# Joining a nonlocal attention and the expert dispatch behind it in one block of a two-layer kernel

**Profile.** How to read it: one execution, slowest core, us unless ns; L and a number is a source line. 1 busy time by engine, 2 the same in 40 slices (tenths; PEclk the granted TensorE clock), 3 DMA queues, 4 the chain that set the end, 5 groups by cost and what they waited for, 6 DMA issues and landing times. The chain is left out here.

```text
span 2454.3 us, 83832 instructions
## 1 busy us (share of the span) xinstructions
PE 2013.7 (82%) x28694; PEld 1525.1 (62%) x28695; DVE 2062.3 (84%) x3713; ACT 1732.3 (71%) x2708; POOL 757.8 (31%) x604
## 2 busy tenths in 40 slices
PE   6649999999999999999996307865897239999994
PEld 3326666666666666666665206642585239999992
DVE  5879999999999999999997756759698747777775
ACT  5569999999999999999994525536687435555551
POOL 3431333132313211122432363430264742222220
PEclk9869999999999999999998559986898569999995
DMA  2013232323232323222232234433111441111115
GB/s 82 1 33 92 72 91 72 91 72 92 71 92 70 91 72 86 77 83 80 78 104 74 81 128 125 117 107 123 37 68 61 152 133 52 48 49 47 47 45 212
DMA packets 285209, 202.98 MB, mean 83 GB/s; under 512 B 153395, under 2 KB 259846, under 8 KB 284870
## 3 DMA queue, kind: packets, MB, share of 16 engines
q1 hardware_dynamic: 271168, 163.57, 23.0%
q0 software_dynamic: 12960, 35.73, 3.9%
q10 hardware_dynamic: 998, 2.62, 0.3%
HBM read 68.98 MB, written 108.60 MB: 72 GB/s over the span
## 5 line engine op out<-in xcount | busy, mean ns | idle before, releaser
L595 DVE TENSOR_TENSOR plow<-prob 128x1024 f16<-128x1024 f32 (+1 forms) x1024 | 1127.1, 1171 | 3.7 <-ACT prob L506 3.7
L506 ACT ACTIVATE prob<-scores 128x1024 f32<-128x1024 f32 x1024 | 999.2, 1025 | 89.1 <-PE scores L638 59.0
L658 PEld LDWEIGHTS outp<-vs,prob 128*128 128x128 bf16 x7680 | 515.5, 98 | 280.4 <-issue 219.8
L658 PE MATMUL outp<-vs,prob 128*128 (+1 forms) x7680 | 603.7, 193 | 25.4 <-DVE plow L595 13.2
L638 PE MATMUL scores<-qT,kT 128*128 (+1 forms) x2048 | 610.7, 380 | 7.2 <-DMA kT<-shift_rows 2.7
L660 PE MATMUL outp<-vs,plow 128*128 (+1 forms) x7680 | 601.2, 193 | 0.0
L660 PEld LDWEIGHTS outp<-vs,plow 128*128 128x128 f16 x7680 | 502.8, 97 | 58.2
L448 POOL TENSOR_TENSOR osum<-osb 128x128 f32<-128x128 f32 x64 | 231.1, 3611 | 822.2 <-DVE rec L600 822.2
L1347 PE MATMUL m1eph<-m1exT,m1ew1c 128*128 128x128 f16 x3408 | 203.8, 220 | 0.3 <-ACT m1exT L1384 0.3
L1476 POOL DMA_INDIRECT expert_rows<-m1eyo,m1edest x71 | 107.6, 1516 | 303.3 <-DVE m1eyo L1448 274.2
L1347 PEld LDWEIGHTS m1eph<-m1exT,m1ew1c 128*128 128x128 f16 x3408 | 194.9, 98 | 1.0 <-ACT m1exT L1384 0.5
(11 more groups left out here) (393 smaller groups left out, 3340.4 us busy)
## 6 DMA issues: line engine op xcount, KB each, us to landing
sorted_rows<-zero SPq DMA_DIRECT2D x128, 522.0 KB, 4.7
staged<-qk SPq DMA_DIRECT2D x73, 128.0 KB, 2.3
m0exr<-sorted_rows SPq DMA_DIRECT2D x71, 130.5 KB
m1exr<-sorted_rows SPq DMA_DIRECT2D x71, 130.5 KB, 2.1
ls_got<-expert_rows SPq DMA_DIRECT2D x8, 1024.0 KB, 5.7
na_staged<-in_L_ffn_W_dram SPq DMA_DIRECT2D x16, 512.0 KB, 3.6
m1dstg<-in_L_ffn_W_dram SPq DMA_DIRECT2D x16, 512.0 KB, 4.4
m1cgot<-expert_rows SPq DMA_DIRECT2D x8, 1024.0 KB, 8.0
```

The source lines that it names most:

```text
L506: act.activation(prob[g % PBUF][:, :], scores[g % 2][:, :], ACT.Exp, scale=1.0 / (QK_SCALE * QK_SCALE)).then_inc(prob_ready, 1)
L595: dve.tensor_tensor(l[:, 0:n], p[:, 0:n], high(p)[:, 0:n], ALU.subtract).then_inc(low_ready, 1)
L658: pe.matmul(to, high(prob[g % PBUF])[:, cols], v, start=(g == 0 and i == 0 and j == 0), stop=False, skip_group_check=True)
```

**Starting point.**

| what | before |
| --- | --- |
| time, median of 3 | 2453.01 us (2451.53 to 2454.74) |
| profiled execution | 2456.01 us, span 2454.3 us |
| TensorE matmul busy | 2013.7 us (82%) |
| VectorE busy | 2062.3 us (84%) |
| ScalarE busy | 1732.3 us (71%) |
| GpSimd busy | 757.8 us (31%) |

**Task.**

```python
# layer 0
x = x + attention_8_heads(ln_c(x))            # x: (1, 256, 64, 64), 4096 tokens
t = tokens(x); t = t + moe_0(ln_t(t))         # 8 experts, top 2, hidden 256
# layer 1
x = x + nonlocal(ln_c(x))                     # theta, phi, g: 256 -> 128; phi and g of 2x2 max-pooled x
#   softmax(theta^T phi) (4096 x 1024) times g, image m3, then m4 = wz m3 + wz_b
t = tokens(x); t = t + moe_1(ln_t(t))
# moe_1: gate = xf @ Wg + bg; top 2 of 8, softmax of the two
#        h = gelu(xf @ W1[e] + b1[e]), hidden 1024; out += share * (h @ W2[e] + b2[e])
```

**Change tried.** Attention and dispatch become one function with one block, written out over ticks without a loop on the chip. In tick r, tile r is projected; a group of four tiles g gets its norm's scales at tick 4g+4, its rows at 4g+5 to 4g+8, its choice at 4g+8 and 4g+9, its slots at 4g+10, and its scatter from then on. `due` tells which group a step has in a tick. The norm's root is worked out by VectorE (a shift and three Newton steps) in place of ScalarE's table. ScalarE, not VectorE, writes the image m3. The bias of wz is two matmuls of one row, not an addition by GpSimd. The order on TensorE, ScalarE and GpSimd changes, too: before it was scores, turn, product with g, projection. The products' and the projection's outputs share one PSUM bank. w2's sixteen pieces come behind attention (from tick 32 on), since its room holds attention's operands until then. `layer1_start` puts its outputs in that room and splits the bias of wz along with the others. MoE 0's dispatch is not changed.

```diff
-def nonlocal_attention(nc, qh, ql, kh, kl, gh, gl, zw, zb_dram, ident32, tok, stats, w1_dram, w1):
+def nonlocal_and_dispatch(nc, qh, ql, kh, kl, gh, gl, zw, zb, prob, pth, ptl, tok, stats, consts, gate_dram, gate_bias_dram,
+                          w1_dram, b1_dram, w2_dram, w1, w2, b1t, weights, tile_expert, tile_row, tile_code, sorted_dram,
+                          ident32, ident16):
...
+        both = ps("both")
+        small = ps("small")
+        outp = both[:, 0:C1]
+        proj = both[:, C1:C1 + D]
...
+        tiles_of = lambda g: range(g * TG, g * TG + TG)
+        in_group = lambda g: slice(g * TG, g * TG + TG)
+        TICKS = range(NT + 7)
+        due = lambda r, i: (r - i) // TG if (r - i) % TG == 0 and 0 <= (r - i) // TG < NGR else None
...
+            def add(r):
+                dve.wait_ge(z_ready, r + 1)
+                dve.scalar_tensor_tensor(out=tok[:, r, :], in0=proj, scalar=1.0 / W_SCALE, in1=tok[:, r, :], op0=ALU.mult,
+                                         op1=ALU.add).then_inc(added, 1)
+                dve.wait_ge(added, r + 1)
+                dve.bn_stats(stats[:, r, :], tok[:, r, :]).then_inc(counted, 1)
+
+            def gather(r):
+                dve.wait_ge(counted, r + 1)
+                dve.bn_aggr(mv[:, r, :], stats[:, r, :]).then_inc(gathered, 1)
+
...
+            def scales(g):
+                c = in_group(g)
+                y, bits = rstd[:, c], rstd[:, c].bitcast(I32)
+                dve.wait_ge(gathered, TG * (g + 1))
+                link(dve.tensor_scalar(var[:, :], mv[:, c, 1], LN_T_EPS, None, ALU.add))
+                link(dve.tensor_scalar(shifted[:, :], var[:, :].bitcast(I32), 1, None, ALU.logical_shift_right))
+                link(dve.tensor_scalar(bits, shifted[:, :], -1.0, ROOT_MAGIC, ALU.mult, ALU.add))
+                link(dve.tensor_scalar(var[:, :], var[:, :], -0.5, None, ALU.mult))
...
+            def prepare(t):
+                row = halves[:, t % RING, :]
+                dve.wait_ge(xn_ready, t + 1)
+                if t >= RING:
+                    dve.wait_ge(sent[t % RING], 16 * TOP * (t // RING))
+                dve.tensor_copy(row[:, 0:D], xn[t % NX][:, :]).then_inc(row_high, 1)
+                dve.wait_ge(row_high, t + 1)
+                dve.tensor_tensor(row[:, D:2 * D], xn[t % NX][:, :], row[:, 0:D], ALU.subtract).then_inc(row_ready, 1)
+
...
+            for r in TICKS:
+                if r + LOOKED < NT:
+                    maxima(r + LOOKED)
+                if r < NT:
+                    add(r)
+                g = due(r, 10)
+                if g is not None:
+                    places(g)
+                g = due(r, 6)
+                if g is not None:
+                    prepare(TG * g)
+                g = due(r, 7)
+                if g is not None:
+                    prepare(TG * g + 2)
+                    prepare(TG * g + 3)
+                g = due(r, 8)
+                if g is not None:
+                    first_choice(g)
+                if r < NT:
+                    gather(r)
+                if r + 2 < NT:
+                    low(r + 2)
+                if r + 1 < NT:
+                    invert(r + 1)
+                g = due(r, 4)
+                if g is not None:
+                    scales(g)
+                g = due(r, 6)
+                if g is not None:
+                    prepare(TG * g + 1)
+                g = due(r, 9)
+                if g is not None:
+                    second_choice(g)
+                for i in range(w2_before(r - 1), w2_before(r)):
+                    w2_low(i)
+            marks["gap"] = link(dve.tensor_tensor(gap[:, :], best[:, 1, :], best[:, 0, :], ALU.subtract))
+            tables()
+            shares()
+            dve.wait_ge(w2_split, NW2)

+            def image(r):
+                act.wait_ge(o_ready, r + 1)
+                act.wait_ge(rec_ready, r + 1)
+                if r >= 2:
+                    act.wait_ge(halves_ready, r - 1)
+                act.activation(m3[r % 2][:, :], outp, ACT.Copy, scale=rec[r % 4][:, 0:1]).then_inc(m3_ready, 1)
+
+            def w1_to_high(r):
+                e, j, c = w1_part(r)
+                act.wait_ge(w1_in[j], 16 * e + 16)
+                if r >= 2:
+                    act.wait_ge(w1_split, r - 1)
+                act.activation(scaled_w1(r), staged[j][:, c], ACT.Copy, scale=W_SCALE)
+                act.activation(w1[:, e, 0, j, c], staged[j][:, c], ACT.Copy, scale=W_SCALE).then_inc(w1_high, 1)
+
+            def w2_to_high(i):
+                act.wait_ge(w2_in[i % 3], 16 * (i // 3 + 1))
+                act.wait_ge(z_ready, NT)
+                act.activation(w2_to(0, i), w2_wide(i), ACT.Copy, scale=W_SCALE).then_inc(w2_high, 1)
+
+            def normed(t):
+                act.wait_ge(scaled, t // TG + 1)
+                if t >= NX:
+                    act.wait_ge(row_ready, t - NX + 1)
+                act.activation(xn[t % NX][:, :], tok[:, t, :], ACT.Identity, bias=shift[:, t:t + 1],
+                               scale=rstd[:, t:t + 1]).then_inc(xn_ready, 1)
+
...
+            for r in TICKS:
+                if r < NT:
+                    image(r)
+                g = due(r, 7)
+                if g is not None:
+                    take(TG * g)
+                    take(TG * g + 1)
+                g = due(r, 8)
+                if g is not None:
+                    take(TG * g + 3)
+                if r + 2 < NT:
+                    high(r + 2)
+                g = due(r, 7)
+                if g is not None:
+                    take(TG * g + 2)
+                if r + LOOKED < NT:
+                    exps(r + LOOKED)
+                g = due(r, 5)
+                if g is not None:
+                    normed(TG * g)
+                    normed(TG * g + 1)
+                g = due(r, 6)
+                if g is not None:
+                    normed(TG * g + 2)
+                    normed(TG * g + 3)
+                g = due(r, 9)
+                if g is not None:
+                    tail(g)
+                if r < NT:
+                    w1_to_high(r)
+                for i in range(w2_before(r - 1), w2_before(r)):
+                    w2_to_high(i)
...
+            def turn(r):
+                pe.wait_ge(exp_ready, r + 1)
+                if r:
+                    pe.wait_ge(lo_ready, r)
...
+            def times_g(r):
+                pe.wait_ge(lo_ready, r + 1)
+                if r:
+                    pe.wait_ge(added, r)
...
+            def project(r):
+                pe.wait_ge(halves_ready, r + 1)
+                pe.matmul(proj, m3h[r % 2][:, :], zw[0], start=True, stop=False)
+                pe.matmul(proj, m3h[r % 2][:, :], zw[1], start=False, stop=False)
+                pe.matmul(proj, m3l[r % 2][:, :], zw[0], start=False, stop=False)
+                pe.matmul(proj, ones[0:1, :], zb[0], start=False, stop=False)
+                pe.matmul(proj, ones[0:1, :], zb[1], start=False, stop=True).then_inc(z_ready, 1)
+
...
+            for r in TICKS:
+                if r + LOOKED < NT:
+                    scores(r + LOOKED)
+                g = due(r, 10)
+                if g is not None:
+                    rank(g)
+                g = due(r, 7)
+                if g is not None:
+                    mult(TG * g)
+                    turn_row(TG * g + 1)
+                g = due(r, 8)
+                if g is not None:
+                    mult(TG * g + 3)
+                if r < NT:
+                    project(r)
+                if r + 2 < NT:
+                    turn(r + 2)
+                g = due(r, 7)
+                if g is not None:
+                    mult(TG * g + 1)
+                    turn_row(TG * g + 2)
+                if r + 1 < NT:
+                    times_g(r + 1)
+                g = due(r, 7)
+                if g is not None:
+                    mult(TG * g + 2)
+                    turn_row(TG * g + 3)
+                g = due(r, 6)
+                if g is not None:
+                    turn_row(TG * g)

+            def split(r):
+                pool.wait_ge(m3_ready, r + 1)
+                if r >= 2:
+                    pool.wait_ge(z_ready, r - 1)
+                pool.tensor_copy(m3h[r % 2][:, :], m3[r % 2][:, :]).then_inc(half_ready, 1)
                 pool.wait_ge(half_ready, r + 1)
+                pool.tensor_tensor(m3l[r % 2][:, :], m3[r % 2][:, :], m3h[r % 2][:, :], ALU.subtract).then_inc(halves_ready, 1)
+
+            def w1_low(r):
+                e, j, c = w1_part(r)
+                pool.wait_ge(w1_high, r + 1)
+                pool.tensor_tensor(w1[:, e, 1, j, c], scaled_w1(r), w1[:, e, 0, j, c], ALU.subtract).then_inc(w1_split, 1)
+
+            def send(t):
+                g = t // TG
+                if t % TG == 0:
+                    pool.wait_ge(slots_ready, g + 1)
+                    pool.wait_ge(tail_ready, g + 1)
+                for i in range(TOP):
```

(285 more changed lines are left out.)

240 lines of the change are left out of this document (139 added, 101 removed).

**Forecast.** The prediction took a loop through three engines, about 7.0 us per tile, as the bound: 241 us loop, 44 behind and 6 start make 291 against 241, so 2503 us; a quarter of the clock's 50 gives 2515 us, range 2455 to 2575.

**After the run.** Change in run time: +3.0%.

The changed kernel takes 2525.93 us (median of 8 runs, 2521.54 to 2531.67), beside 2453.9 us for the kernel before on the same chip: a ratio of 1.0297, 95% interval 1.0283 to 1.0311. It is slower by 72 us. The profiled span is 2523.6 us.

The account below looks back on a forecast made before the run.

Parts of the forecast that it names:

- The ring: Joint loop: low half, split, projection, turn, high part, exponentials, two w1 copies run in series, about 7.0 us per tile.
- What bounded the kernel before: Attention, about 121 us, bound by TensorE with VectorE close behind; MoE 1's dispatch, 118 us, no engine busy over 72.
- The dispatch's work in the loop: Joint loop: norms and takes that ScalarE adds on each group of four, about 0.8 us per tile.
- The sum: Whole change: 6 us start, 241 loop and 44 behind make 291 against 241, 2503 us; with the clock 2515.
- The stretch behind attention: Behind the joint loop: w2's sixteen pieces, some 2 us apart as before, and the tables, 44 us by estimate.
- The clock: Joint loop: a partly falling TensorE clock stretches turn and projection, adding up to 50 us; a quarter of that taken.
- The way to the other side: Joint loop: engines run ahead, only VectorE's sum counts, about 5.6 us a tile, 2442 us; chance of faster 0.14.
- start and loop: Joint stretch: 6 us of start, then about 32 x 7.0 + 17, so 241 us for the loop.

**Why the prediction was right.**

**The main cause is the order of the steps in a tick, not the work in it.** The forecast was that projecting tile r ahead of turning tile r+2 ties ScalarE's copies of w1, GpSimd's low half and split, TensorE's projection and turn, and ScalarE's high part and exponentials into one ring, some 7.0 us a tile where attention had taken 3.8. The ring is there, at 7.07 us in a light tick, one in which no dispatch work lies on it. With all dispatch work moved behind attention the light tick stayed at 7.07 us and the mean at 7.34 us, against 3.76 us before: the new order, with the image now on ScalarE, costs 3.58 us a tile, about 111 us over 31 ticks, with the low clock of some ticks in it. With the turn put ahead of the projection and nothing else changed, the kernel took 2492.16 us in place of 2525.93; with w1's low half put behind the split, 2503.89 us; with both changes, 2496.08 us. None of them adds or removes an instruction.

**How far the order goes.** With both changes the ticks ahead of the dispatch's first work took 4.94 us, so 2.1 of the 3.3 us by which the light tick had grown come from the order. The other 1.2 us belong to the rest of attention's new form: TensorE's product with g now waits, for instance, until VectorE has added the tile before (0.61 us in one such tick). No run isolates that. In the whole, about half of the excess came back, from 72 us to 37 with the turn ahead of the projection. With the ring open the dispatch's work costs about 2 us a tile (a mean tick of 6.98 us, beside 4.94 without it).

**What bounded the kernel before** was said to be TensorE in attention, with VectorE close behind, and no engine in the dispatch. That held: TensorE was busy for 107.20 of 108 us in attention, so its tick of 3.8 us is TensorE's row of work, and the ring replaced it with a latency.

**The dispatch's work in the loop** was put at 0.8 us a tile, by what ScalarE adds on the ring. Measured 0.76 us: 8.10 us mean with it, 7.34 without, and some of that is the clock's (below). The idle time that the ring makes takes up the rest of the dispatch's work. The sum did not follow the 0.8, though: over 32 tiles that is 26 us, and it took 17.

**The stretch behind attention** was mis-sized: 44 us by estimate, from w2's pieces 2 us apart and the tables. In the kernel before, the last seven pieces had started 2.4 us apart. The stretch measured 60.8 us from the last row tile's statistics to the experts' first load. ScalarE began on w2 only 10 us after the last row tile, behind norms that waited for VectorE, a delay for which the estimate had no term, and its sixteen pieces then started 2.66 us apart on average (2018.18 to 2058.10 us), most of them waiting for their load, while loads and scatter together moved 235 GB/s.

**The clock** was given 12 us, a quarter of a possible 50, for a longer turn and projection. It was granted 0.84 in the joint loop and 1.00 in attention before. In the joint loop 13 turns took 1.45 to 1.97 us, together 10 us longer than at 1.10 each. That is near the 12, though it leaves out the projection. With the dispatch moved behind attention 8 turns took 1.5 us or more, together 5.6 us longer; one of 1.97 us was granted 0.50 and one of 1.10 us 1.00, and their ticks took 8.25 and 7.07 us. By these turns some 4 of the 24 us that the dispatch's work seems to add (31 ticks of 0.76 us) are the clock's, by estimate. The Trainium skill, page "TensorE: Matmul & The Clock Gate", section "HAM oscillation — how this bites in real kernels", describes a matmul loop whose waits for loads drop the clock in every pass and so lengthen the loop. The trace agrees in part: the clock dropped and the ticks grew, but in 8 ticks of the 31 and not in each, and the waits were for other engines.

**The way to the other side**, 2442 us if only VectorE's sum of 5.6 us a tile counted, needed the engines to run ahead. They could not: VectorE was busy for 168.16 of 264 us. Even with the ring opened by both changes of order the mean tick was 6.98 us, so these alone don't reach that time.

**The sum** was counted from 1757 us of the span in both kernels. From there, start and loop took 251 us, where 247 and 12 for the clock were forecast; the stretch behind them took 61 us for 44, and the old kernel 243 us for 241. That is 69 us slower and not 62, the difference of the profiled spans (2523.6 and 2454.3 us). So the loop was put 8 us too high and the stretch behind it 17 us too low; that the two partly cancelled, to 2515 us forecast and 2525.93 us measured, was luck. The ring's 7.0 us was also better than its working: the steps as listed add up to 6.8 us, and overlaps would make that less. In one tick of the trace the projection, put at 0.5 us, took 0.76 us from its start to the start of the turn.

The Trainium skill, page "Perfetto Trace Analysis", section "Optimization Strategy", says that interleaving regimes with different most-contended engines may help. No run here shows a gain in the whole: 61 us were won behind attention and 134 us lost in it, and with the ring opened the kernel still took 2492 to 2496 us, beside 2455.27 for the kernel before.

**What to carry to other kernels.**

When two stages are merged into one software pipeline, write down for each engine the order of its steps in a tick and follow the waits around; a ring that returns to the same engine within one tick sets the tick by its latency, however idle the engines are. Steps of different tiles are in one tick so that they don't wait for each other: an in-order engine that takes the late tile's last step first passes that tile's whole delay on to the tile that should run ahead. Add up the ring, not only each engine's work, before counting hidden work as a gain. And expect the hidden work to cost more once the ring is open: here 0.76 us a tile became about 2.

**What the runs showed of the hardware.**

A VectorE operation on 128x4 elements, part of the norm's root, takes 0.16 us, but 1.03 to 1.15 us once in each of seven groups. Each time it began within 0.15 us of the start of GpSimd's subtraction of w1's halves and ended with it: in one tick GpSimd's ran from 1891.55 to 1892.70 us and VectorE's from 1891.68 to 1892.71 us. Both read two tiles from SBUF. With the turn ahead of the projection and w1's low half behind the split, the same happens in each of seven groups, at 1.08 us, to an operation that squares one tile. The Trainium skill, page "SBUF — State Buffer", section "Summary: rules for kernel authors", says that when a VectorE operation has two SBUF inputs while the GpSimd operation reads SBUF, the second to issue blocks until the first is done; the trace agrees. Two inputs were not needed, though: with the turn alone put ahead of the projection, a VectorE operation on 128x4 fp32 elements with one input tile ended with GpSimd's subtraction in each of seven groups, at 1.01 us once and at 0.24 to 0.37 us six times, where it takes 0.15 to 0.17 us otherwise. In the changed kernel, at one such operation a group and about 0.9 us each, it is some 6 us of VectorE's time in all, in a loop that VectorE doesn't bound.
